# Scores of two units side by side in four PSUM banks, in a two-layer retention block with a gated side FFN

### Which function is being tuned?

```
xn = layernorm(X)
# two layers, 8 heads of 16 channels
for i in range(2):
    Xn = layernorm(X, ln1_w[i], ln1_b[i])
    Q, K = rotate(Xn @ WQ[i]), rotate(Xn @ WK[i]);  V = Xn @ WV[i]
    scores = (Q @ K.T) * decay_mask                 # causal, with a decay per head
    Y = groupnorm(scores @ V, gn_w[i], gn_b[i])
    Y = (silu(Xn @ WG[i]) * Y) @ WO[i] + X
    X = silu(layernorm(Y, ln2) @ ffn_w1[i] + ffn_b1[i]) @ ffn_w2[i] + ffn_b2[i] + Y
# beside them, 384 hidden channels
side = (silu(xn @ w_gate.T / 127) * (xn @ w_up.T / 127)) @ (w_down / 127).T
out = X_in + X_of_two_layers(xn) + side
```

### What does the change do?

- The scores of an even unit stand in columns 0 to 255 of the four SC banks, those of an odd unit in columns 256 to 511. `scores(u)` and `scores(u + 1)` of a pair can follow each other; `mask_scores` of either waits until both are there.
- The rows of the second sequence are loaded in third place and not in fifth; `ln1_w` and `ln1_b` have a semaphore each.
- The repeated chunk of xT (the third of three, for the swapped heads) is written by an activation of its own, `x_wrap`, with its own count `xT_wrapped`; `project` does Q of both tiles, then the even heads of K and V, and waits for the repeated chunk only before the odd heads. `project` is now one call for both tiles.
- The reversed K pairs are rotated in one VectorE instruction for both tiles, not in two. The centring of the V weights is two instructions, not three.
- The warm-up before the first transpose has 9 products, not 12.
- The hand-written lists of all five engines are in another order, and the X banks of nearly all steps are other ones. `state`, `attend` and the other steps are unchanged, and so is their number.

```diff
             sp.dma_start(rows_of(xall, 0), rows_of(x_v, 0)).then_inc(ld_x[0], 16)
+            vector(sp, ln1_w, LN1W).then_inc(ld_ln1w, 16)
+            sp.dma_start(rows_of(xall, 1), rows_of(x_v, 1)).then_inc(ld_x[1], 16)
             sp.dma_start(msk[:, 0:CAUSAL], masks[:, 0:CAUSAL]).then_inc(ld_ident, 16)
-            vector(sp, ln1_w, LN1W).then_inc(ld_ln1, 16)
-            vector(sp, ln1_b, LN1B).then_inc(ld_ln1, 16)
-            sp.dma_start(rows_of(xall, 1), rows_of(x_v, 1)).then_inc(ld_x[1], 16)
+            vector(sp, ln1_b, LN1B).then_inc(ld_ln1b, 16)
             sp.dma_start(rot[:, 0, :, :], rot_v[:, 0, :, :]).then_inc(ld_cos, 16)
             sp.dma_start(rot[:, 1, :, :], rot_v[:, 1, :, :]).then_inc(ld_sin, 16)
             for k, W in enumerate((w_gate, w_up)):
...
             def x_affine(u):
                 s, _ = UNITS[u]
-                need(ld_ln1, 32)
+                need(ld_ln1w, 16)
+                need(ld_ln1b, 16)
                 need(x_turned, u + 1)
                 need(qkv_done, u - BUF + 1)
                 need(g_done, u - BUF + 1)
                 turned = X[X_TURN[u]][:, 0:S].rearrange("p (t c i) -> p t c i", t=T, c=2)
-                nc.scalar.activation(xT[u % BUF][:, :, 0:2, :], turned, ACT.Identity, bias=col(LN1B + s), scale=col(LN1W + s))
+                nc.scalar.activation(xT[u % BUF][:, :, 0:2, :], turned, ACT.Identity, bias=col(LN1B + s), scale=col(LN1W + s)).then_inc(xT_ready, 1)
+
+            def x_wrap(u):
+                s, _ = UNITS[u]
+                need(ld_ln1w, 16)
+                need(ld_ln1b, 16)
+                need(x_turned, u + 1)
+                need(qkv_done, u - BUF + 1)
+                turned = X[X_TURN[u]][:, 0:S].rearrange("p (t c i) -> p t c i", t=T, c=2)
                 nc.scalar.activation(xT[u % BUF][:, :, 2, :], turned[:, :, 0, :], ACT.Identity, bias=col(LN1B + s),
-                                     scale=col(LN1W + s)).then_inc(xT_ready, 1)
+                                     scale=col(LN1W + s)).then_inc(xT_wrapped, 1)
 
             def gate(u):
                 need(g_done, u + 1)
...
-                for t in range(T):
-                    pairs = SC[:, h + t, D:2 * D].rearrange("p (n a) -> p n a", a=2)[:, :, ::-1]
-                    nc.vector.tensor_tensor(rsin[u % BIG][:, t, D:2 * D].rearrange("p (n a) -> p n a", a=2), pairs,
-                                            rot[:, 1, t, D:2 * D].rearrange("p (n a) -> p n a", a=2), ALU.mult)
+                pairs = SC[:, h:h + 2, D:2 * D].rearrange("p t (n a) -> p t n a", a=2)[:, :, :, ::-1]
+                nc.vector.tensor_tensor(rsin[u % BIG][:, :, D:2 * D].rearrange("p t (n a) -> p t n a", a=2), pairs,
+                                        rot[:, 1, :, D:2 * D].rearrange("p t (n a) -> p t n a", a=2), ALU.mult)
...
             def mask_scores(u, k):
                 need(ld_msk, 16)
-                need(scores_done, u + 1)
+
+                need(scores_done, 2 * (u // 2) + 2)
                 need(y_done, u - BIG + 1)
                 pair = slice(2 * MASK_ORDER[u % 2][k], 2 * MASK_ORDER[u % 2][k] + 2)
                 nc.vector.tensor_tensor(sc[u % BIG][:, pair, :, :],
-                                        SC[:, pair, 0:S].rearrange("p g (t n) -> p g t n", n=P),
+                                        SC[:, pair, S * (u % 2):S * (u % 2) + S].rearrange("p g (t n) -> p g t n", n=P),
                                         causal.rearrange("p (g t) n -> p g t n", g=2), ALU.mult).then_inc(masked, 1)
...
                 nc.vector.tensor_reduce(vmean[s][:, :], wqkv[s][:, 2, :, :], AX_X, ALU.add).then_inc(wv_sum, 1)
                 dve.wait_ge(wv_sum, s + 1)
-                nc.vector.tensor_scalar(vmean[s][:, :], vmean[s][:, :], -1.0 / HD, None, ALU.mult).then_inc(wv_mean, 1)
-                dve.wait_ge(wv_mean, s + 1)
-                nc.vector.tensor_tensor(wqkv[s][:, 2, :, :], wqkv[s][:, 2, :, :],
-                                        vmean[s][:, :].unsqueeze(2).broadcast_to([P, H, HD]), ALU.add).then_inc(wv_ready, 1)
+                nc.vector.scalar_tensor_tensor(out=wqkv[s][:, 2, :, :], in0=vmean[s][:, :].unsqueeze(2).broadcast_to([P, H, HD]),
+                                               scalar=-1.0 / HD, in1=wqkv[s][:, 2, :, :], op0=ALU.mult, op1=ALU.add).then_inc(wv_ready, 1)
...
-            def project(u, t, col=False):
+            def project(u, col=False):
                 s, _ = UNITS[u]
+                w = wqkv[s]
+                banks = [SC[:, 2 * (u % 2) + t, 0:3 * D].rearrange("p (c h k) -> p c h k", c=3, h=H) for t in range(T)]
+                rows, swapped = ([xT[u % BUF][:, t, c:c + 2, :].rearrange("p c i -> p (c i)") for t in range(T)] for c in range(2))
                 need(xT_ready, u + 1)
                 need(ld_qkv[s], 48)
+                for t in range(T):
+                    product(banks[t][:, 0, :, :].rearrange("p h k -> p (h k)"), w[:, 0, :, :].rearrange("p h k -> p (h k)"), rows[t],
+                            col, start=True, stop=True)
                 need(wv_ready, s + 1)
-                bank = SC[:, 2 * (u % 2) + t, 0:3 * D].rearrange("p (c h k) -> p c h k", c=3, h=H)
-                rows, swapped = (xT[u % BUF][:, t, c:c + 2, :].rearrange("p c i -> p (c i)") for c in range(2))
-                product(bank[:, 0, :, :].rearrange("p h k -> p (h k)"), wqkv[s][:, 0, :, :].rearrange("p h k -> p (h k)"), rows, col, start=True, stop=True)
-                product(bank[:, 1:3, 0::2, :], rows, wqkv[s][:, 1:3, 0::2, :], col, start=True, stop=True)
-                m = product(bank[:, 1:3, 1::2, :], swapped, wqkv[s][:, 1:3, 1::2, :], col, start=True, stop=True)
-                if t == T - 1:
-                    m.then_inc(qkv_done, 1)
+                for t in range(T):
+                    product(banks[t][:, 1:3, 0::2, :], rows[t], w[:, 1:3, 0::2, :], col, start=True, stop=True)
+                need(xT_wrapped, u + 1)
+                for t in range(T):
+                    m = product(banks[t][:, 1:3, 1::2, :], swapped[t], w[:, 1:3, 1::2, :], col, start=True, stop=True)
+                m.then_inc(qkv_done, 1)
...
                 need(kT_ready, u + 1)
+                o = S * (u % 2)
                 for t in range(T):
                     for h in range(2):
                         for g in range(G):
                             rows = slice(32 * g, 32 * g + 32)
-                            m = mm(SC[h * C:(h + 1) * C, g, t * P:(t + 1) * P], kT[u % BIG][rows, t * P + h * C:t * P + (h + 1) * C],
+                            m = mm(SC[h * C:(h + 1) * C, g, o + t * P:o + (t + 1) * P], kT[u % BIG][rows, t * P + h * C:t * P + (h + 1) * C],
                                    qm[u % BIG][rows, t, 2 * h:2 * h + 2, :].rearrange("p c n -> p (c n)"), start=True, stop=True)
...
-            warm_up(12)
+            warm_up(9)
             x_turn(0)
             warm_up(4)
-            project(0, 0)
-            project(0, 1)
+            project(0)
             x_turn(1)
+            project(1)
+            side_turn(0)
+            pe.wait_ge(xT_wrapped, 1)
+            k_turn(0)
+            pe.wait_ge(snT_ready, 1)
+            state(0)
             project_gate(0)
-            side_weight_turn(0)
-            project(1, 0)
-            project(1, 1)
-            pe.wait_ge(xT_ready, 2)
-            side_weight_turn(1)
-            pe.wait_ge(sw_ready, 1)
-            k_turn(0)
-            project_gate(1)
-            pe.wait_ge(g_ready, 1)
-            state(0)
+            pe.wait_ge(kT_ready, 1)
+            k_turn(1)
             pe.wait_ge(v_ready, 1)
             pe.wait_ge(v_ready, 2)
             scores(0)
+            scores(1)
+            pe.wait_ge(kT_ready, 2)
+            x_turn(2)
+            pe.wait_ge(state_ready, 1)
+            x_turn(3)
+            pe.wait_ge(g_ready, 1)
+            state(1)
+            pe.wait_ge(xT_wrapped, 2)
+            attend(0)
+            pe.wait_ge(xT_wrapped, 3)
+            side_weight_turn(0)
+            pe.wait_ge(masked, 3)
+            project(2)
+            pe.wait_ge(xT_wrapped, 4)
+            attend(1)
+            pe.wait_ge(sw_ready, 1)
+            project_gate(1, col=True)
+            pe.wait_ge(masked, 4)
+            project(3, col=True)
             pe.wait_ge(g_ready, 2)
-            side_turn(0)
-            pe.wait_ge(kT_ready, 1)
-            k_turn(1)
-            pe.wait_ge(state_ready, 1)
-            state(1)
-            pe.wait_ge(masked, 2)
-            scores(1)
-            pe.wait_ge(sw_ready, 2)
-            attend(0)
-            pe.wait_ge(snT_ready, 1)
-            x_turn(2)
+            project_gate(2, col=True)
+            pe.wait_ge(ys_ready, 1)
+            state(2)
             pe.wait_ge(state_ready, 2)
-            side_in(0, 0)
-            pe.wait_ge(kT_ready, 2)
-            attend(1)
-            pe.wait_ge(masked, 3)
-            project(2, 0)
-            project(2, 1)
-            pe.wait_ge(xT_ready, 3)
-            x_turn(3)
```

(246 more changed lines are left out.)

1258 lines of the change are left out of this document (511 added, 747 removed).

### What did one profiled run look like?

One profiled execution on the slowest core, in us unless ns is written; L12 is line 12 of the kernel. 1 busy time (PEld: TensorE's weight loads), 2 busy tenths in 40 slices (PEclk: granted clock), 3 DMA queues, 4 the chain that ended last, 5 costly groups with the idle time before them and its releaser, 6 DMA issues.

```text
span 192.2 us, 8229 instructions
## 1 busy us (share of the span) xinstructions
PE 182.0 (95%) x3403; PEld 157.2 (82%) x3403; DVE 154.8 (81%) x498; ACT 106.1 (55%) x293; POOL 121.8 (63%) x148
## 2 busy tenths in 40 slices
PE   7986959999999999999999999999999989999994
PEld 7864848888878897989967899797898868899993
DVE  1798888999999999999879997875886788779210
ACT  2286425853974676575838436675176646334540
POOL 4458598448993988599736694734499256666300
PEclk9999978999999999999999999999999999999999
DMA  6988700000000000000000001001000100010100
GB/s 89 301 178 150 166 0 5 0 3 7 5 2 3 0 3 7 0 3 3 27 3 3 7 0 31 3 2 31 7 0 2 31 3 3 3 32 2 31 27 28
DMA packets 16981, 5.78 MB, mean 30 GB/s; under 512 B 9392, under 2 KB 16432, under 8 KB 16944
## 3 DMA queue, kind: packets, MB, share of 16 engines
q1 hardware_dynamic: 13680, 4.99, 11.1%
q10 hardware_dynamic: 3264, 0.26, 1.3%
HBM read 4.21 MB, written 1.05 MB: 27 GB/s over the span
## 4 chain that ended last, share of the span: by engine, by line
PE 85%; SPq 5%; DVE 3%; DMA 2%; issue 2%; ACT 1%; DVEq 0%
PE X L1182 40%; PE X L1185 14%; PE SC L1182 7%; PE SC L1255 5%; PE X L1266 4%; PE X L1242 3%; PE X L1270 3%; DMA xall<-in_L_attn_X 2%; PE SC L1185 2%; PE X L1205 2%; PE X L1230 2%; PE X L1286 2%; SPq L229 1%; PE X L1314 1%; DVE sc L791 1%
## 5 line engine op out<-in xcount | busy, mean ns | idle before, releaser
L596 POOL TENSOR_TENSOR grs<-gsum,half 128x16 f32<-128x16 f32 x16 | 46.9, 2935 | 21.5 <-DVE gsum L806 21.3
L354 ACT ACTIVATE hT<-X,vcol 128x256 f32<-128x256 f32 x64 | 26.8, 470 | 15.8 <-PE X L1182 10.7
L1182 PE MATMUL X<-w,hT 128*128 128x128 f32 x208 | 26.6, 276 | 0.0
L590 POOL TENSOR_TENSOR qk<-rcos,rsin 128x512 f32<-128x512 f32 x16 | 20.4, 1276 | 8.7 <-DVE rsin L773 8.4
L1182 PEld LDWEIGHTS X<-w,hT 128*128 128x128 f32 x208 | 24.9, 192 | 0.6 <-issue 0.2
L1182 PE MATMUL X<-y2T,w 128*128 128x256 f32 x96 | 24.3, 386 | 0.3 <-DVE yres L835 0.3
L791 DVE TENSOR_TENSOR sc<-SC,msk 128x512 f32<-128x512 f32 x32 | 20.9, 678 | 0.9 <-PE SC L1255 0.9
L366 ACT ACTIVATE sg<-X 128x256 f32<-128x256 f32 x24 | 9.2, 383 | 19.1 <-PE X L1182 12.7
L1182 PEld LDWEIGHTS X<-y2T,w 128*128 128x128 f32 x96 | 17.0, 190 | 2.9 <-DVE yres L835 0.7
L571 POOL TENSOR_TENSOR rs<-ve,half 128x2 f32<-128x2 f32 x24 | 16.9, 704 | 1.9
L569 POOL TENSOR_TENSOR ve<-mv,eps 128x2 f32<-128x2 f32 x24 | 5.0, 210 | 20.2 <-DVE mv L724 19.9
(11 more groups left out here) (93 smaller groups left out, 442.1 us busy)
## 6 DMA issues: line engine op xcount, KB each, us to landing
w<-in_L_attn_ffn_w SPq DMA_DIRECT2D x4, 256.0 KB, 4.3
out<-xall SPq DMA_DIRECT2D x8, 128.0 KB, 1.8
xall<-in_L_attn_X SPq DMA_DIRECT2D x4, 128.0 KB, 4.0
rot<-in_rotation SPq DMA_DIRECT2D x2, 256.0 KB, 4.0
xall<-in_L_attn_X SPq DMA_DIRECT2D x1, 512.0 KB, 4.5
qint<-in_L_ffn_w_gate SPq DMA_DIRECT2D x1, 192.0 KB, 4.4
qint<-in_L_ffn_w_up SPq DMA_DIRECT2D x1, 192.0 KB, 4.7
qint<-in_L_ffn_w_down SPq DMA_DIRECT2D x1, 192.0 KB, 3.0
```

Of the source, the lines that this page charges most:

```text
L354: h = nc.scalar.activation(hT[u % BUF][:, f, :], X[FFN_IN[k][u]][:, r * S:(r + 1) * S], ACT.Silu, bias=col(B1 + s * NF + f))
L590: nc.gpsimd.tensor_tensor(qk[u % BUF][:, :, :], rcos[u % BIG][:, :, :], rsin[u % BIG][:, :, :], ALU.add).then_inc(qk_ready, 1)
L596: nc.gpsimd.tensor_tensor(grs[u % BUF][:, :], gsum[u % BUF][:, :], half[:, :], ALU.pow).then_inc(grstd_ready, 1)
L1182: return mm(out_, lhsT, rhs, **how)
```

### What were the times without the change?

| | |
|---|---|
| time, median of 3 runs | 194.84 us (193.64 to 195.07) |
| the profiled execution: time, span | 193.96 us, 192.2 us |
| TensorE matmul busy | 182.0 us, 95% of the span, 3403 instructions |
| VectorE busy | 154.8 us, 81% |
| GpSimd busy | 121.8 us, 63% |
| ScalarE busy | 106.1 us, 55% |
| TensorE's share of the chain that ended last | 85% |
| mean granted clock of TensorE | 0.991 |

### Faster or slower?

New time over old: 1.0222, so slower.

| | before | after |
|---|---|---|
| time, median | 194.32 us (193.64 to 195.07, 4 runs) | 198.56 us (197.93 to 199.6, 4 runs) |
| the profiled execution: span | 192.2 us | 197.0 us |
| TensorE matmul busy | 182.0 us | 182.7 us |
| TensorE without a matmul (span less busy) | 10.2 us | 14.3 us |
| mean granted clock of TensorE | 0.991 | 0.974 |

The changed kernel is slower: the ratio is 1.0222, with a 95% interval of 1.0156 to 1.0289. The ratios leave out disturbed executions, so they are not always the quotient of the medians. The page of the profiled execution after the change has these lines.

The account below looks back on a forecast made before the run. TensorE was taken to bound the kernel, so the gain had to come from the first 30 us: 4.8 us won, 1.6 us given back. The forecast was 191.6 us, with a range of 188.8 to 195.0 us.

Parts of the forecast that it names:

- TensorE bounds the kernel, and the middle stays: From 30 to 180 us TensorE is busy 148.5 of 149.9 us, so at most 1.4 us can be won there.
- The gain has to come from the first 30 us: At the start, waits of 0.40, 0.65 and 2.05 us and about 1.7 us of low clock, together 4.8 us to win.
- The 0.65 us of waiting for the masks of unit 0 ahead of the scores of unit 1: TensorE's wait in the first 30 us; all 0.65 us go, since scores of units 0 and 1 follow each other.
- the 0.40 us for the centred V weights: Wait before the first projection; most of the 0.40 us go, since Q is projected before these weights are needed.
- The 2.05 us before the first output projection go for the most part: Between attend(0) and project_out(0), about 6 us of work over a chain of about 6 us removes most of the 2.05 us.
- And with them perhaps the low clock: After the 2.05 us gap the clock stands at 0.57 for 3.94 us; this cost of about 1.7 us perhaps goes.
- I give back 1.6 us: Of the 4.8 us, 1.6 are lost to side products and a transpose coming later and rotation waits of units 2 and 3.
- The masks wait for both units of a pair, and TensorE waits in the saturated middle: Strongest way to slower: 0.5 us for each of eight pairs, start won in part, 196.5 us; slower by over 1%: 0.12.

### Why was the prediction wrong?

**The main cause.** The changed order of GpSimd's list put the addition of the second layer's bias to the rows of sequence 0 ahead of the group-norm root of unit 0. The load of that bias is issued at 20.1 us and lands at about 23.5. GpSimd stood still for 7.4 us for it, and the root started at 26.28 us with its sums ready since 22.55. With this one step moved behind the roots the kernel took 192.68 us, a ratio of 0.9986 (0.9945 to 1.0027) to the kernel before, where the change as it is has 1.0222. With the order kept and only the load issued sooner it took 192.93 us (1.0024). The same step moved forward in the old kernel made that one 4.5% slower. Three runs from three sides, so this is shown. The change moved many other steps too, and what they cost and gave comes out nearly even, as that ratio of 0.9986 says.

**"TensorE bounds the kernel, and the middle stays": right.** From 40 to 180 us it is busy for 139.4 of 140 us after the change, and 138.9 before.

**"The gain has to come from the first 30 us": the right place, with the wrong sign.** The 0.65 us of waiting for the masks of unit 0 ahead of the scores of unit 1 did go, and so did the 0.40 us for the centred V weights and 1.0 us for the evacuated V that I had not counted.

**"The 2.05 us before the first output projection go for the most part": the step that failed.** I counted 6 us of TensorE's work between `attend(0)` and `project_out(0)` against a chain of 6 us, and took the chain's length from the trace of before, where the root started as soon as the sums were there. In the new list of GpSimd another step stood ahead of it that needed a late load. That could be read in the two kernels, from GpSimd's list (which the printed part of the diff leaves out) and from the order of the loads. The chain became 3.7 us longer, and TensorE waited 2.3 us for the scaled y, no shorter than before.

**"And with them perhaps the low clock": failed with it.** The clock did not stay up: it fell within the wait for the scaled y and stood at 1.2 GHz from 28.9 to 39.1 us; the mean went from 0.991 to 0.974. With the step moved back the trace has 1.00 until the last matmuls. Over ten executions of that kernel the mean was 1.00 in six and 0.99 in four, and the kernel before has both as well, so the list does not settle the clock alone. The trace's span is 6.5 us shorter than that of the changed kernel, 190.5 against 197.0: 3.4 us less without a matmul (10.9 against 14.3) and 3.1 us less busy (179.6 against 182.7), for the same products. The second part goes with the half rate. Of the 3.4 us only 2.3 are the wait for the scaled y. Another 1.4 are a shorter stop within the attention step of unit 0, 0.19 us against 1.56. That step comes ahead of the wait in TensorE's list, and the stop's length differs from execution to execution, so those 1.4 us are not put down to the bias; some small waits went the other way. The times of the runs are the better price of the one step: 2.4%.

**"I give back 1.6 us": too little.** Even without the wait for the bias the change is worth nothing that can be measured. With that wait gone, the 2.05 us ahead of the first output projection are gone as well, but TensorE waits for things it did not wait for before, or for longer: 1.5 us in two stops for the rotated K (0.2 us in one stop before), 1.2 us in two for xT (0.2 us), 0.7 us for a gate, 0.6 us for the identity matrix that is loaded later, and 1.4 us without a semaphore within the projection of unit 3. These sum to 5.4 us, of which 0.4 stood there before. The 0.6 us for the identity matrix are no loss either: with three warm-up products fewer the first transpose starts at 5.85 us, where it was 6.17. The other 4.4 us take back what the first 30 us had won (0.40, 0.65, 1.0 and 2.05 us). Which of them is bought by which part of the change was not taken apart; loading the identity sooner again changed the ratio from 0.9986 only to 0.9965 (0.9923 to 1.0007).

**"The masks wait for both units of a pair, and TensorE waits in the saturated middle": did not happen.** The time ended on that side, but not by that way: no wait for a mask is in the list of TensorE's waits after the change, and the middle is full.

**What stays open.** Whole products in place of three early ones cut into column groups made the kernel 2.2% slower with the bias out of the way, the ratio going from 0.9986 to 1.0203. The arithmetic is the same and the instructions are fewer. The trace has more stops without a semaphore (4.1 against 2.2 us) and longer busy times in groups of small matmuls (11.8 against 10.7 us for the scores, of which 0.6 are the first two scores run at the half rate in that execution). All of the stops but one, of 0.35 us in both traces, are waits for instructions to be loaded, as the last section shows. They account for 1.9 of the 5.4 us between the two traces; what makes the rest is open. The change itself makes 28 products whole that were cut before, which the prediction did not count; whether they carry a price of this kind was not tried.

### What carries over to other kernels?

When the lists of in-order engines are changed together, look in each list for the first step that needs a late load, and for what stands behind it: an engine at 62% busy set the end here, since one step that nobody needed soon stood ahead of one that all needed. Cost a new order by the chain through every engine's new list, not by the old chain's length. And a stop of TensorE costs more than its length when the clock falls in it: here a stop of 2.3 us went with 3.1 us more of busy time. The Trainium skill, Perfetto Trace Analysis, section Optimization Strategies, says to work on the engines that keep an idle TensorE waiting; this trace agrees, as one step of GpSimd moved was worth 2.4%.

### What did the hardware show that was not expected?

- TensorE waits for its own instructions in dense groups of small matmuls. In the traces of the eight kernels (the two and the six of the experiments) it has 24 stops of 0.19 us or more, 1.56 us at the most, with no semaphore behind them. Counted from the start of TensorE's list with the weight loads and waits, they come behind 449, 705, 962, 1986, 2754, 3265, 4802, 5313, 6082 or 6338 instructions: all of these lie a multiple of 256 apart, within one. In the changed kernel, for instance, the stop in `attend(0)` comes behind 217 matmuls and that in the projection of unit 3 behind 343, and the 126 matmuls between them are 252 instructions with their weight loads and 256 with four waits. Each stop ended 2.2 to 2.9 us after a packet of 16,384 bytes had started on the queue that loads instructions. How long the stop in `attend(0)` was varied with when that packet started: it started at 17.00, 17.55, 17.90 and 18.27 us in four kernels with the same list up to there, and the stop was 0.19, 0.47, 1.20 and 1.56 us. What sets the start of the packet was not looked at. The Trainium skill, Runtime: NRT & Kernel Launch, section Instruction fetch mechanics, says that instructions are fetched in blocks of 256, 16 KiB each, and that the crossing is mostly hidden. The count and the size agree; the crossing was not hidden in these groups.
- So a stop of this kind moves when instructions are added or taken away ahead of it, and it shows where a boundary falls into a dense group. With the step moved back there is one such stop after the first 30 us (0.27 us); with three early steps whole, which takes away 96 instructions, there are five (2.6 us together).
- With 48 fewer matmuls in the trace, of the same arithmetic, the kernel was 2.2% slower (ratio 1.0203 against 0.9986).
- A root of 128 x 16 on GpSimd takes 2.9 us and one of 128 x 2 takes 0.7 us, while the addition of 128 x 256 beside them takes 0.73 us; two such roots in a row are the longest piece in the GpSimd list of the kernel before (5.80 us).
